# Attention scores on halves of TensorE's rows, and where their causal masks are added

## The chip, the cores and the metric

The kernel runs on one core of a Trainium2 chip. Its time is the device time of one execution in microseconds (us). Three runs of the kernel before took 1051.1, 1050.08 and 1046.13 us; their median is 1050.08.

A core has TensorE (PE in the profile, its weight loads PEld), VectorE (DVE), ScalarE (ACT) and GpSimd (POOL), each with its own queue, and SyncE (SP), which here only issues DMAs. The engines wait for each other by semaphores. TensorE writes to PSUM, eight banks of 128 partitions by 512 floats.

## The reference

Four sequences of 512 tokens with 128 channels go through two layers, each with an attention and a feed-forward part that read the same normalised input. What matters here are two causal softmax attentions with 16 heads: one of head size 8 in the first layer, and one of head size 4 inside the second layer's feed-forward part.

```python
# layer 0, attention (HD = 8)
add_mask = jnp.where(i[:, None] >= i[None, :], 0.0, NEG)
scores = jnp.einsum('bhqd,bhkd->bhqk', q, k) * SCALE + add_mask
attn = jax.nn.softmax(scores, axis=-1)
out = jnp.einsum('bhqk,bhkd->bhqd', attn, v)
...
# layer 1, inside the mixture of experts' block (HD = 4)
scores = jnp.einsum("bhqd,bhkd->bhqk", q, k) / jnp.sqrt(jnp.float32(HD))
scores = jnp.where(causal, scores, -jnp.inf)
attn = jax.nn.softmax(scores, axis=-1)
```

Beside them stand a layer norm, a gated feed-forward of 384, a hierarchical attention (512 tokens in blocks of 16, five levels) and eight experts of which two are chosen for a token.

## The kernel before

One program handles the four batches in turn. All order is written by hand: `batches` calls `junction`, `head` and `rest`, and each engine's block walks the same lists (`pieces_at`, `maxima_at`, `places_beside`, `ENDINGS`), so PE, VectorE and ScalarE agree on which piece comes when. `product_plan` gives each product of PE a PSUM place and counts its uses; PE waits until the place was drained, its reader until it was filled.

**Scores.** The query and key of a head are split into three bf16 parts each and stacked as rows, so that one bf16 matmul gives a product of nearly fp32 precision. A stack has 48 rows of these parts and two rows for the negated maxima (`MROW`), and fits a slot of 64 rows. Two heads, `r` = 0 and 1, share the 128 partitions of `ks`. In `qs` each head has its own 128 rows, with zeros in the half of the other head; so a matmul over 128 rows gives the scores of one head alone.

**Maxima.** For each head and each of four blocks of 128 queries, `scores_q` (line 1427) makes scores of that block against the keys up to it, 128 to 512 columns. A second matmul (line 1430) adds the causal mask `hidden` of the diagonal block through an identity. `row_maxima` (line 1173) on VectorE reduces the bank to one column of `maxima`. There are 16 heads x 4 blocks = 64 of them in each attention, 16 in a group `g` of four heads. After a group, PE transposes the maxima (`turn_maxima`, line 1436), VectorE splits them into two bf16 rows, and SP writes these rows into `qs` by DMA (line 660).

**Transposed scores, exponential, weighing.** `scores_k` (line 1446) makes the scores of 128 keys against the later queries for both heads of a step, less the maximum; a mask (line 1449) goes on each. ScalarE takes the exponential of both at once (line 850). `weigh` (line 1461) multiplies them by the values, four heads side by side in 32 columns each. A step is one block of keys of two heads; each attention has 32 steps.

**Where the maxima stand.** In each attention 32 maxima come ahead of the first step and 32 beside the first 16 steps, two a step. In layer 0 the ones ahead stand between experts' matmuls of the batch before (in the first batch they stand alone). In layer 1 they stand in the units of the hierarchical attention: unit `u` takes `MAX1_SHARE[u]` of them, the first half between its scores and its weighing, the others alternating with its projections. The first waits until the DMAs of the stack have landed (`stack_in`, lines 630 to 650).

**Banks.** Ahead of the steps, maxima in layer 0 rotate through three banks; beside the steps both attentions use two.

## Time and profile before

| | |
|---|---|
| median of three runs | 1050.08 us |
| the profiled execution, device time | 1050.26 us |
| its span | 1048.3 us |
| PE busy | 921.8 us, 88% of the span, 9448 instructions |
| PEld busy | 564.0 us, 54%, 9496 |
| DVE busy | 551.7 us, 53%, 1517 |
| ACT busy | 487.4 us, 46%, 906 |
| POOL busy | 92.3 us, 9%, 167 |
| chain that ended last | PE 66%, DVE 11%, SPq 8%, ACT 5%, issue 4%, DMA 3% |
| mean granted clock of TensorE | 0.967 of full speed |

Busy time is the union of an engine's instructions, from start to end. Matmuls are pipelined: a row's duration holds the latency too, and two rows may overlap. How long a matmul holds PE is read from the distance of two starts. In the groups by line, "(+3 forms)" means that shapes are mixed in a mean. An idle time has behind an arrow what ended it. The timeline merges rows that follow each other: "x8" stands for eight instructions.

A second view of the page shows 40 slices of the span, with PE's granted clock in tenths of full speed, which is 2.4 GHz:

```
PE   3487799999999979999999978999999987989787
DVE  4472244755683525664685434574667253565343
PEclk9699699999999989999999998999999998999899
```

### The profile page before, as it was taken

How to read it: one execution, taken by the hardware profiler on the slowest of the kernel's cores; microseconds unless marked ns; L12 is line 12 of the kernel's file. 1: busy time of each engine (PE TensorE's matmuls, PEld its weight loads, DVE VectorE, ACT ScalarE, POOL GpSimd, SP SyncE). 2: the span in 40 equal slices, each digit the busy share in tenths (PEclk: the TensorE clock that was granted, in tenths of full speed). 3: DMA queues.
4: the chain of work that ended last, by engine and by line, in shares of the span. 5: the costliest groups of instructions: out<-in, count | busy, mean ns of one | idle time of the engine just before them, and what ended most of it. 6: DMA issues, size and time to landing. Idle time of an engine off the chain costs nothing.

```text
span 1048.3 us, 22964 instructions
## 1 busy us (share of the span) xinstructions
PE 921.8 (88%) x9448; PEld 564.0 (54%) x9496; DVE 551.7 (53%) x1517; ACT 487.4 (46%) x906; POOL 92.3 (9%) x167
## 2 busy tenths in 40 slices
PE   3487799999999979999999978999999987989787
PEld 1144356565555556556554646646555555656554
DVE  4472244755683525664685434574667253565343
ACT  1144366643246356643425465654314545654321
POOL 4000210000000301000000210100000030100000
PEclk9699699999999989999999998999999998999899
DMA  7300010001200010000400020000210010000000
GB/s 252 132 3 18 17 26 3 2 2 24 39 2 2 25 43 3 3 2 3 61 1 2 1 57 13 3 2 2 42 21 3 2 37 22 3 3 2 1 0 11
DMA packets 22743, 23.30 MB, mean 22 GB/s; under 512 B 5232, under 2 KB 21488, under 8 KB 22128
## 3 DMA queue, kind: packets, MB, share of 16 engines
q1 hardware_dynamic: 21056, 20.19, 8.1%
q10 hardware_dynamic: 1584, 1.65, 0.5%
q8 instruction: 75, 1.23, 0.5%
q14 instruction: 28, 0.23, 0.1%
HBM read 9.24 MB, written 1.05 MB: 10 GB/s over the span
## 4 chain that ended last, share of the span: by engine, by line
PE 66%; DVE 11%; SPq 8%; ACT 5%; issue 4%; DMA 3%; POOL 1%; ACTq 0%; DVEq 0%; POOLq 0%
PE psum L1551 10%; PE psum L1461 8%; PE psum L1427 7%; SPq L650 7%; PE psum L1446 5%; DVE maxima L1173 5%; PE psum L1757 4%; PE psum L1697 4%; PE psum L1564 4%; PE psum L1500 3%; PE psum L1723 2%; PE psum L1703 2%; PE psum L1449 2%; PE psum L1430 2%; DVE wide L1270 2%
## 5 line engine op out<-in xcount | busy, mean ns | idle before, releaser
L1173 DVE TENSOR_REDUCE maxima<-psum 128x1 f32<-128x128 f32 (+3 forms) x512 | 230.1, 484 | 151.6 <-PE psum L1430 150.0
L850 ACT ACTIVATE probs<-psum 128x1024 f32<-128x1024 f32 (+3 forms) x256 | 174.0, 705 | 172.5 <-PE psum L1449 172.5
L1427 PE MATMUL psum<-ks,qs 128*128 128x128 bf16 (+3 forms) x512 | 148.2, 309 | 43.8 <-DMA ks<-parts 25.8
L1551 PE MATMUL psum<-hT,w_w 128*128 128x512 f32 x256 | 124.7, 610 | 3.8 <-DVE wide L1270 3.4
L1427 PEld LDWEIGHTS psum<-ks,qs 128*128 128x128 bf16 x512 | 49.8, 98 | 129.4 <-DVE maxima L1173 76.4
L1446 PE MATMUL psum<-qs,ks 128*128 128x256 bf16 (+3 forms) x512 | 109.8, 300 | 8.7 <-ACT probs L850 3.3
L1430 PE MATMUL psum<-hidden,ident_b 128*128 128x128 bf16 x512 | 109.5, 222 | 0.0
L1461 PE MATMUL psum<-probs,v_aug 128*32 128x512 f32 (+3 forms) x1024 | 95.2, 444 | 0.0
L995 ACT ACTIVATE a_bd<-sT 32x256 f32<-32x256 f32 x192 | 78.7, 410 | 2.5
L1564 PEld LDWEIGHTS psum<-w_w,wide 128*128 128x128 f32 x512 | 64.2, 192 | 24.0 <-issue 19.4
L1564 PE MATMUL psum<-w_w,wide 128*128 128x128 f32 x512 | 69.4, 279 | 3.7 <-issue 3.7
L1697 PE MATMUL psum<-xn1T,w_qkv 128*128 128x512 f32 x128 | 69.0, 649 | 3.9 <-DVE x L1087 3.9
L1449 PE MATMUL psum<-hidden,ident_b 128*128 128x128 bf16 x512 | 69.5, 219 | 0.0
L1551 PEld LDWEIGHTS psum<-hT,w_w 128*128 128x128 f32 x256 | 44.1, 193 | 44.7 <-issue 32.1
L1430 PEld LDWEIGHTS psum<-hidden,ident_b 128*128 128x128 bf16 x512 | 50.9, 99 | 20.2 <-issue 14.7
L1757 PE MATMUL psum<-a_bd,v_h 128*64 128x128 f32 (+3 forms) x1024 | 61.3, 263 | 0.0
L1449 PEld LDWEIGHTS psum<-hidden,ident_b 128*128 128x128 bf16 x512 | 47.4, 98 | 24.9
L1757 PEld LDWEIGHTS psum<-a_bd,v_h 128*64 128x64 f32 x1024 | 51.7, 141 | 9.3 <-issue 6.1
L1446 PEld LDWEIGHTS psum<-qs,ks 128*128 128x128 bf16 x512 | 40.2, 98 | 29.6 <-ACT probs L850 14.8
L1697 PE MATMUL psum<-coarse,w_qkv 128*128 128x256 f32 x128 | 44.3, 434 | 10.7 <-ACT v_h L970 9.8
L880 ACT ACTIVATE xn<-psum 128x512 f32<-128x512 f32 x32 | 19.1, 597 | 71.6 <-PE psum L1551 71.6
L782 POOL TENSOR_TENSOR s<-s,hmx 128x256 f32<-128x256 f32 x48 | 29.6, 617 | 257.3 <-DVE hmx L1357 257.3
(148 smaller groups left out, 1197.6 us busy)
## 6 DMA issues: line engine op xcount, KB each, us to landing
w_w<-in_w SPq DMA_DIRECT2D x3, 1024.0 KB, 8.3
qs<-parts SPq DMA_DIRECT2D x48, 64.0 KB
ks<-parts SPq DMA_DIRECT2D x48, 64.0 KB
w_qkv<-in_qkv SPq DMA_DIRECT2D x1, 1536.0 KB, 6.9
...
qs<-m_hi SPq DMA_DIRECT2D x64, 2.0 KB
```

The lines of the kernel that those rows point to most:

```text
L850: act.activation(probs[:, n % P_RING, :, 0:width], psum[:, k:k + R, 0:width], ACT.Exp, scale=(1.0 / HD0, 1.0 / HD1 ** 0.5)[a])\
L995: ins = act.activation(a_bd[rows, u % 2, :, rows], sT[rows, u % 2, :, :], ACT.Exp, scale=HDH ** -0.5)
L1173: dve.tensor_reduce(maxima[:, g % 2, at:at + 1], s, AX.X, ALU.max)\
L1427: pe.matmul(psum[:, k, 0:(t + 1) * P], qs[:, C * r + c, t * P:(t + 1) * P], ks[:, c, 0:(t + 1) * P], start=True, stop=True)
L1430: pe.matmul(psum[:, k, t * P:(t + 1) * P], ident_b[:, :], hidden[:, 0, :], start=False, stop=True, skip_group_check=True).then_inc(*ends(b ...
L1446: pe.matmul(psum[:, k + r, 0:N - kb * P], ks[:, c, kb * P:(kb + 1) * P], qs[:, C * r + c, kb * P:N], start=True, stop=True)
L1449: ins = pe.matmul(psum[:, k + r, 0:P], ident_b[:, :], hidden[:, 1, :], start=False, stop=True, skip_group_check=True)
L1461: ins = pe.matmul(psum[32 * j:32 * j + 32, k, kb * P:N], v_aug[:, kb, g * GH + j, :], probs[:, n % P_RING, r, 0:N - kb * P], start=(kb == ...
L1551: ins = pe.matmul(psum[:, k + i, :], w[("w1", "w3")[i]][:, e, fc * P:(fc + 1) * P], hT[:, :], start=True, stop=True)
L1564: ins = pe.matmul(psum[:, k, t * P:(t + 1) * P], wide[:, 2 * (e % 2) + fc, t * P:(t + 1) * P], w["w2"][:, e * FC1 + fc, :], start=(t == 0 ...
L1697: pe.matmul(psum[:, k, 0:n], lhs, rhs, start=True, stop=True).then_inc(*ends(b, *key))
L1757: ins = pe.matmul(to, v, rhs, start=(t == 0), stop=(level == LEVELS), skip_group_check=True)
```

## The change

The stacks of `qs` now lie in the rows of their own slot, as those of `ks` do, and `qs` has half the columns. Each score matmul covers the 64 rows of one slot, at both places (`scores_q`, `scores_k`). The transposed scores' masks go on as halves of 64 keys: an identity of 64 rows, once for keys 0 to 63 (64 columns) and once for keys 64 to 127 (128 columns), for each of the two heads. The maxima lose their mask matmul. VectorE's reduction becomes `tensor_tensor_reduce`, which adds the row `mask` (zeros, and the triangle at the end) to the scores, writes the sum back to PSUM and gives the maximum. The maxima alternate between the halves `r` = 0 and 1, each with its own order of query blocks. In layer 1 the units 5 to 12 take four maxima each, and the units before none.

```diff
@@ -72,7 +72,13 @@
 STEPS = T * GH // R
 OT_AT = 5
 MT_AT = 6
-TURN = (0, 3, 1, 2)
+TURN = ((0, 3, 1, 2), (3, 0, 2, 1))
+
+
+def place_of(i):
+
+    r, k = i % R, i // R
+    return r, k // T, TURN[r][k % T]
 LAG = 3
 MAXIMA = G * SOFT
 PAIRS = G * STEPS
@@ -81,7 +87,7 @@
 AHEAD, BESIDE_FROM = (2 * SOFT, 2 * SOFT), (0, 0)
-MAX1_SHARE = (0, 0, 0, 2, 3, 3, 3, 3, 3, 3, 4, 4, 4)
+MAX1_SHARE = (0, 0, 0, 0, 0, 4, 4, 4, 4, 4, 4, 4, 4)
 MAX_FROM, MAX_TO = 4, 6
 BANK, PLACES = 4, 12
...
@@ -427,11 +433,12 @@
-        zeros = sb("zeros", [P, N], BF16)
+        mask = sb("mask", [P, N + P], BF16)
+        ident_h = sb("ident_h", [P, 2, P], BF16)
...
@@ -451,7 +458,7 @@
-        qs = sb("qs", [P, H, N], BF16)
+        qs = sb("qs", [P, C, N], BF16)
...
@@ -626,14 +633,14 @@
-                    to = qs[SLOT * r + MROW:SLOT * r + MROW + 2, C * r:C * (r + 1), :]
-                    sp.dma_start(to, zeros[0:2 * C, :]).then_inc(stack_in[a][0], 16)
+                    to = qs[SLOT * r + MROW:SLOT * r + MROW + 2, :, :]
+                    sp.dma_start(to, mask[0:2 * C, 0:N]).then_inc(stack_in[a][0], 16)
...
@@ -708,14 +714,20 @@
         def _(pool):
             pool.memset(qs[:, :, :].rearrange("p h n -> p (h n)").bitcast(F32), 0.0).then_inc(setup_pool[0], 1)
             pool.memset(v_aug[:, :, :, :], 1.0).then_inc(setup_pool[0], 1)
+            pool.memset(ident_h[:, :, :], 0.0).then_inc(setup_pool[0], 1)
             pool.memset(a_bd[:, :, :, :], 0.0).then_inc(setup_pool[0], 1)
             pool.memset(coarse[:, :, 2 * P - BLOCK:2 * P], 0.0).then_inc(setup_pool[0], 1)
             pool.memset(hidden[:, :, :], 0.0).then_inc(setup_pool[0], 1)
-            pool.wait_ge(setup_pool[0], 5)
-            for k, sign in enumerate((-1, 1)):
-                pool.affine_select(out=hidden[:, k, :], in_=hidden[:, k, :], compare_op=ALU.is_ge, fill=NEG,
-                                   base=0, pattern=[[sign, P]], channel_multiplier=-sign)\
+            pool.memset(mask[:, N:N + P], 0.0).then_inc(setup_pool[0], 1)
+            pool.wait_ge(setup_pool[0], 7)
+            pool.affine_select(out=mask[:, N:N + P], in_=mask[:, N:N + P], compare_op=ALU.is_ge, fill=NEG,
+                               base=0, pattern=[[-1, P]], channel_multiplier=1).then_inc(setup_pool[0], 1)
+            for r in range(R):
+                to = hidden[SLOT * r:SLOT * r + SLOT, :, :]
+                pool.wait_ge(setup_pool[0], 8 + r)
+                pool.affine_select(out=to, in_=to, compare_op=ALU.is_ge, fill=NEG,
+                                   base=0, pattern=[[-SLOT, 2], [1, P]], channel_multiplier=-1)\
                     .then_inc(setup_pool[0], 1)
             pool.wait_ge(in_first[0], 16 * len(FIRST))
...
@@ -1093,7 +1105,7 @@
-            dve.memset(zeros[:, :], 0.0).then_inc(setup_dve[0], 1)
+            dve.memset(mask[:, 0:N], 0.0).then_inc(setup_dve[0], 1)
@@ -1101,6 +1113,12 @@
+            dve.wait_ge(setup_pool[0], 3)
+            for r in range(R):
+                rows = slice(SLOT * r, SLOT * r + SLOT)
+                for half in range(2):
+                    dve.tensor_copy(ident_h[rows, half, SLOT * half:SLOT * half + SLOT], w["ident"][rows, rows])\
+                        .then_inc(setup_dve[0], 1)
...
@@ -1166,12 +1184,12 @@
             def row_maxima(b, a, g, i):
-                t = TURN[i % T]
-                width, at = (t + 1) * P, i // T * T + t
+                r, cc, t = place_of(i)
+                width, at = (t + 1) * P, (r * (GH // R) + cc) * T + t
                 s = psum[:, bank(b, "smax", a, g, i), 0:width]
                 dve.wait_ge(*fill(b, "smax", a, g, i))
-                dve.tensor_reduce(maxima[:, g % 2, at:at + 1], s, AX.X, ALU.max)\
-                    .then_inc(*frees(b, "smax", a, g, i))
+                dve.tensor_tensor_reduce(s, s, mask[:, N + P - width:N + P], 1.0, NEG, ALU.add, ALU.max,
+                                         maxima[:, g % 2, at:at + 1]).then_inc(*frees(b, "smax", a, g, i))
             def negate_maxima(b, a, g):
@@ -1421,14 +1439,12 @@
             def scores_q(b, a, g, i):
-                r, cc, t = i // (SOFT // R), i // T % (GH // R), TURN[i % T]
+                r, cc, t = place_of(i)
                 c = g * GH // R + cc
                 k = product(b, "smax", a, g, i)
-                pe.matmul(psum[:, k, 0:(t + 1) * P], qs[:, C * r + c, t * P:(t + 1) * P],
-                          ks[:, c, 0:(t + 1) * P], start=True, stop=True)
-
-                pe.matmul(psum[:, k, t * P:(t + 1) * P], ident_b[:, :], hidden[:, 0, :], start=False, stop=True,
-                          skip_group_check=True).then_inc(*ends(b, "smax", a, g, i))
+                rows = slice(SLOT * r, SLOT * r + SLOT)
+                pe.matmul(psum[:, k, 0:(t + 1) * P], qs[rows, c, t * P:(t + 1) * P],
+                          ks[rows, c, 0:(t + 1) * P], start=True, stop=True).then_inc(*ends(b, "smax", a, g, i))
             def turn_maxima(b, a, g):
                 k = product(b, "mT", a, g)
@@ -1443,11 +1459,15 @@
                 if i == 0:
                     pe.wait_ge(*nth(m_in[g], b, 16 * M_DMAS * (a + 1)))
                 for r in range(R):
-                    pe.matmul(psum[:, k + r, 0:N - kb * P], ks[:, c, kb * P:(kb + 1) * P],
-                              qs[:, C * r + c, kb * P:N], start=True, stop=True)
-                for r in range(R):
-                    ins = pe.matmul(psum[:, k + r, 0:P], ident_b[:, :], hidden[:, 1, :], start=False, stop=True,
-                                    skip_group_check=True)
+                    rows = slice(SLOT * r, SLOT * r + SLOT)
+                    ins = pe.matmul(psum[:, k + r, 0:N - kb * P], ks[rows, c, kb * P:(kb + 1) * P],
+                                    qs[rows, c, kb * P:N], start=True, stop=True)
+                for half in range(2):
+                    n = SLOT * (half + 1)
+                    for r in range(R):
+                        rows = slice(SLOT * r, SLOT * r + SLOT)
+                        ins = pe.matmul(psum[:, k + r, 0:n], ident_h[rows, half, :], hidden[rows, half, 0:n],
+                                        start=False, stop=(half == 1), skip_group_check=True)
                 ins.then_inc(*ends(b, "st", a, g, i))
             def weigh(b, a, g, i):
```

The queue of PE in the first attention, double step behind `turn_maxima` of the first group. `L1427` and `L1430` (before) are maxima with masks, `L1446` and `L1449` transposed scores with masks, `L1461` the weighing. Before:

```order
L1427 MATMUL psum<-ks,qs 128x128
L1430 MATMUL psum<-hidden,ident_b 128x128
L1446 MATMUL psum<-qs,ks 128x384 x2
L1449 MATMUL psum<-hidden,ident_b 128x128 x2
L1427 MATMUL psum<-ks,qs 128x512
L1430 MATMUL psum<-hidden,ident_b 128x128
L1446 MATMUL psum<-qs,ks 128x384 x2
L1449 MATMUL psum<-hidden,ident_b 128x128 x2
L1427 MATMUL psum<-ks,qs 128x256
L1430 MATMUL psum<-hidden,ident_b 128x128
L1436 MATMUL psum<-w_ident,maxima 16x128
L1461 MATMUL psum<-probs,v_aug 32x512 x4
```

The same place of the changed kernel, where `L1446` is the maxima's matmul, `L1463` and `L1469` the transposed scores and their masks, and `L1481` the weighing:

```order
L1446 MATMUL psum<-ks,qs 128x256
L1463 MATMUL psum<-qs,ks 128x384 x2
L1469 MATMUL psum<-hidden,ident_h 128x64 x2
L1469 MATMUL psum<-hidden,ident_h 128x128 x2
L1446 MATMUL psum<-ks,qs 128x384
L1463 MATMUL psum<-qs,ks 128x384 x2
L1469 MATMUL psum<-hidden,ident_h 128x64 x2
L1469 MATMUL psum<-hidden,ident_h 128x128 x2
L1446 MATMUL psum<-ks,qs 128x384
L1452 MATMUL psum<-w_ident,maxima 16x128
L1481 MATMUL psum<-probs,v_aug 32x512 x4
```

The places of the maxima among the steps are the same; their masks are gone, the steps' masks are four instead of two, and the widths follow in another order.

The queue of PE in unit 3 and the start of unit 4 of the hierarchical attention. `w_qkv` marks projections, `rot,probs` (or `kT,qT`) a unit's scores, `a_bd,v_h` its weighing. Before:

```order
L1427 MATMUL psum<-ks,qs 128x128
L1430 MATMUL psum<-hidden,ident_b 128x128
L1757 MATMUL psum<-a_bd,v_h 64x128 x8
L1716 LDWEIGHTS ident_b
L1723 MATMUL psum<-rot,probs 32x32 x32
L1697 MATMUL psum<-coarse,w_qkv 128x256
L1427 MATMUL psum<-ks,qs 128x512
L1430 MATMUL psum<-hidden,ident_b 128x128
L1697 MATMUL psum<-coarse,w_qkv 128x256
L1703 MATMUL psum<-w_qkv,xn1T 128x256 x2
```

In the changed kernel unit 3 has no maxima; this is the first unit that has them, number 5, from its scores on:

```order
L1743 MATMUL psum<-rot,probs 32x32 x32
L1446 MATMUL psum<-ks,qs 128x128
L1446 MATMUL psum<-ks,qs 128x512
L1777 MATMUL psum<-a_bd,v_h 64x128 x8
L1717 MATMUL psum<-xn1T,w_qkv 128x512
L1446 MATMUL psum<-ks,qs 128x512
L1717 MATMUL psum<-xn1T,w_qkv 128x512
L1446 MATMUL psum<-ks,qs 128x128
L1717 MATMUL psum<-xn1T,w_qkv 128x512
L1446 MATMUL psum<-ks,qs 128x256
L1446 MATMUL psum<-ks,qs 128x384
L1777 MATMUL psum<-a_bd,v_h 64x128 x8
```

The first maximum of the layer, which waits for the stack, stood at the head of unit 3 and stands in unit 5 now. Two of a unit's four follow each other, and two stand alone between projections.

## Rows read from the trace of the kernel before

**Rows 1.** Windows: length; busy of PE, PEld, DVE, ACT, POOL; clock, DMA, GB/s.

```profile
280.00:301.00 21.00, 19.65 (x121) 11.79 (x119) 18.69 (x47) 4.20 (x7) 0.00 (x0) 1.00 0.01 2
301.00:322.00 21.00, 19.52 (x182) 10.20 (x186) 16.07 (x41) 11.47 (x17) 0.00 (x0) 1.00 0.01 2
322.00:338.00 16.00, 15.17 (x156) 7.52 (x148) 2.63 (x9) 11.16 (x18) 0.00 (x0) 1.00 0.01 3
384.60:394.00 9.40, 8.79 (x172) 6.61 (x175) 2.93 (x8) 3.97 (x10) 0.62 (x1) 0.74 0.01 2
480.00:494.00 14.00, 13.75 (x119) 9.40 (x118) 3.61 (x8) 5.51 (x11) 0.00 (x0) 1.00 0.01 4
```

**Rows 2.** Groups by line: busy, mean ns, idle before and its releasers.

```profile
L1173 DVE TENSOR_REDUCE maxima<-psum 128x1 f32<-128x128 f32 (+3 forms) x512 | 230.1, 484 | 151.6 <-PE psum L1430 150.0
...
L1427 PE MATMUL psum<-ks,qs 128*128 128x128 bf16 (+3 forms) x512 | 148.2, 309 | 43.8 <-DMA ks<-parts 25.8
...
L1427 PEld LDWEIGHTS psum<-ks,qs 128*128 128x128 bf16 x512 | 49.8, 98 | 129.4 <-DVE maxima L1173 76.4
...
L1173 DVE TENSOR_REDUCE maxima<-psum 128x1 f32<-128x128 f32 x128 | 36.3, 284 | 57.4 <-PE psum L1430 56.7
```

**Rows 3.** Timeline of F: start, us, engine, line, what, idle before.

```profile
301.50 0.59 PE L1446 MATMUL psum<-qs,ks 128*128 128x512 bf16 x2 [0.97 <-DVE maxima L1173]
...
308.33 0.85 PE L1461 MATMUL psum<-probs,v_aug 128*32 128x384 f32 x8
...
309.12 0.34 PE L1427 MATMUL psum<-ks,qs 128*128 128x384 bf16 x1
...
309.55 0.76 DVE L1173 TENSOR_REDUCE maxima<-psum 128x1 f32<-128x384 f32 x2 [0.58 <-PE psum L1430]
...
310.16 0.39 PE L1427 MATMUL psum<-ks,qs 128*128 128x512 bf16 x1 [0.32 <-DVE maxima L1173]
...
310.92 0.64 PE L1461 MATMUL psum<-probs,v_aug 128*32 128x256 f32 x8
...
311.50 0.34 PE L1427 MATMUL psum<-ks,qs 128*128 128x384 bf16 x1
...
322.38 0.34 PE L1427 MATMUL psum<-ks,qs 128*128 128x384 bf16 x1
```

**Rows 4.** Timeline of the first batch's stage E.

```profile
49.41 0.23 PE L1427 MATMUL psum<-ks,qs 128*128 128x128 bf16 x1 [0.20 <-DVE maxima L1173]
...
51.00 0.23 PE L1427 MATMUL psum<-ks,qs 128*128 128x128 bf16 x1 [0.21 <-DVE maxima L1173]
```

**Rows 5.** Timeline of VectorE in the sums of squares.

```profile
249.74 0.29 DVE L1134 CUSTOM_DVE_ANT_0 ao<-xn 128x128 f32<-128x128 f32 x1
...
249.95 0.08 DVE L1134 DVE_READ_ACCUMULATOR2_ANT rms<- 128x1 f32 x1
249.95 0.29 DVE L1134 CUSTOM_DVE_ANT_0 ao<-xn 128x128 f32<-128x128 f32 x1
```

**Rows 6.** First batch's units, waits; second batch's units, timeline.

```profile
PE psum L1427 <- DMA ks<-parts: 1.8, 1, 1.8
...
384.66 0.29 PE L1427 MATMUL psum<-ks,qs 128*128 128x128 bf16 x1 [4.60 <-DMA ks<-parts]
...
384.98 1.98 PE L1757 MATMUL psum<-a_bd,v_h 128*64 128x128 f32 x16
...
399.14 1.09 PE L1757 MATMUL psum<-a_bd,v_h 128*64 128x128 f32 x16
```

**Rows 7.** Timeline of PE where the tile shape changes.

```profile
397.07 1.08 PE L1697 MATMUL psum<-xn1T,w_qkv 128*128 128x512 f32 x2
...
398.08 0.76 PE L1723 MATMUL psum<-rot,probs 64*32 64x32 f32 x64
...
403.40 0.22 PE L1430 MATMUL psum<-hidden,ident_b 128*128 128x128 bf16 x1
...
403.55 1.09 PE L1757 MATMUL psum<-a_bd,v_h 128*64 128x128 f32 x16
```

11 lines of the change are left out of this document (5 added, 6 removed).

## The prediction

> **What bounds the kernel now.** I read the windows first, then the groups by line, then single stretches of the timeline. Names: S is one matmul of scores for a maximum (512 of them, 128 to 512 columns, mean 320), ST the two transposed score matmuls of a step, W the weighing (eight passes for two steps). A double step is two steps: S0, ST, S1, ST', S2, W, S3. All numbers are us.
>
> [rows 1] split one batch. 280 to 301 is stage E, 32 S ahead of attention 0 beside expert matmuls: PE and VectorE are both nearly full. 301 to 322 is F, the eight double steps that still carry S: PE 19.5 busy, VectorE 16.1 of 21. 322 to 338 is G0, steps without S. 480 to 494 is the end of the same part of attention 1 with its endings, G1 (463 to 494), where PE is full and ScalarE is not. From 384.6 PE runs at a granted clock of 0.74, after a wait of 4.60 for the stacked keys [rows 6].
>
> The groups [rows 2] say who waits: VectorE 150 for S, PE's weight load 76 for a maximum to free its bank, PE 25.8 for the DMA of keys. PE and VectorE wait for each other in turn, so neither busy share is the bound; F must be read as a loop. [rows 3]: S3 starts at 309.12, its reduction at 309.55, only then (0.55 later) can S1 start at 310.16, W starts at 310.92, S3 again at 311.50. That is 2.38 with a W of 256 columns. W costs 0.32 more with 512 columns, ST' more at greater width; F has eight of them in 20.9 (ST at 301.50 to the last S3 at 322.38), mean 2.61.
>
> **The change, part by part.** Its own execution took 1050.26 for a span of 1048.3, within 0.2 of the median 1050.08; the sum is made against 1050.26.
>
> (1) VectorE's price. A reduction becomes a masked reduce: the main instruction and an accumulator read. The trace has that pair on 128 columns in SBUF: main 0.29, next main 0.21 later, the read ending with the main [rows 5]. Reductions pace at four (1280 columns) in 1.59 where nothing else is in the way [rows 4]; a column costs 1.04 ns (mean 484 ns at a mean of 320 columns against 284 at 128 [rows 2]), 1280 of them 1.33, so 0.065 is over for each. The pair's 0.21 less 128 columns leaves 0.08. I take +0.015 each, a floor of 1.65 for four. No row here has this instruction reading and writing PSUM. Bounds: 0 more, or a second pass over the columns, +0.33 each. The nearest row is the pair itself, which reads SBUF twice and writes it, so I take the value near the low end.
>
> (2) PE's price. At clock 1.00 a column is 1/2.4 ns. Before, an S is 0.133 plus its mask 0.053; ST is 0.267 plus two masks 0.107. After, if the two row halves run at once: a pair of S on opposite halves is the wider one, mean 0.187 for two; ST is 0.133, masks 0.027+0.053. That the halves overlap is not shown by any row of 64x128 tiles. What is shown: W's eight passes of 384 columns (0.32 each alone) take 0.64 to stream [rows 3], four at once by columns; and 64 instructions on 64x32 tiles, alternating halves, take 0.76 [rows 7], 0.01 each. Bounds for a pair: 0.133 and 0.267; I take 0.133. For the masks, four weight loads could cost 0.055 each: 0.08 to 0.22; I take 0.12.
>
> The Trainium skill (TensorE: Matmul & The Clock Gate, section "Measured speedup vs the span model") has four row tiles at 3.07 times, not 4. At that efficiency a pair would be an estimated 0.17; over some 400 pairs that matter it would take about 10 us from the gain. The terms here stay at 0.133.
>
> (3) F. After, widths run 128, 512, 512, 128, 256, 384, 384, 256, so S3 is narrow. Loop through S1: S3 ready 0.28 after its start, reduction 0.36, 0.06 to S1; S1 0.19, second half of ST' 0.13, masks 0.12, S2 0.19, switch 0.10, W 0.535, switch 0.15: 2.11. Loop through S0 (its bank must be free for S2): 0.28, two reductions 0.70, 0.05, S2 0.19, 0.10, 0.535, 0.15: 2.0. They alternate with VectorE's floor of 1.65 and the m_hi, m_lo and normalise work between; I take 2.22. Saved: 0.39 x 8 x 8 stages = **-25**. What is late next is W in PE's order, then VectorE. Bounds: -61 (VectorE's floor), -10 (no overlap).
>
> (4) G0. ScalarE is busy 11.2 of 16, PE 15.2 [rows 1]: they wait for each other, about two groups of 8 a side. ScalarE's work, 5.6 of 8 a group, stays as the floor. Each of a group's eight ST is 0.11 shorter on the mean (0.374 to 0.25); all of them on the path are 0.9, and I take 0.75: x 2 groups x 4 batches = **-6** (0, if ScalarE's waits are W's alone, to -13, if they nearly go).
>
> (5) G1. PE full: 16 ST at -0.12 = -1.9 a batch, but four spread transposes and the output turns now stand between 64-row tiles, about 8 more switches of 0.1: -1.1, x 4 = **-4.5** (-8 to +4).
>
> (6) Units. A unit is about 5.5. No S before unit 5 instead of unit 3, so the first S comes some 11 after 380. The keys landed at 384.6, so they are there. PE's keys wait is 25.8 in all. 1.8 in the first batch's units and 4.6 in each other's go, 15.6; the remaining 10.2 is the first head's, unchanged [rows 2, 6]. Slow clock behind it: the same 16 passes took 1.98 against 1.09 [rows 6], with what follows 1.2, x 3 = 3.6. So -19.2. Who could be late instead: ScalarE, whose copies free the banks of the projections and which can catch up in today's wait; I allow +0.6 a batch (0 to 2). The later S stand alone between f32 projections of 128x128. Today both are 128x128. A switch of tile shape is seen in a projection's two passes of 0.43 from 397.07 to 397.93 and the 64x32 tiles at 398.08, 0.15, and mask 403.40 + 0.05 to 403.55, 0.10 [rows 7]. 14 such S: +0.25 -0.05 each = 2.8; seven adjacent pairs -1.3, the last four -0.4. +1.1 a batch. Units: -19.2 + 6.8 = **-12.5** (-19 to -3).
>
> The Trainium skill (TensorEngine Tiling (Array Packing), section "Key Properties") says that changing the tiling mode drains the engine. That speaks against this change. The gaps of 0.10 to 0.15 agree with it in size for column and mixed tiles; whether 64x128 against 128x128 counts as a change no row tells. Without that drain units, E and G1 would come out an estimated 20 us better.
>
> (7) E. PE loses 32 masks (1.7) and gains the overlap of 16 pairs (1.3), against 32 switches (3.2 to 4) round the 16 expert pieces; VectorE +0.5, and both are nearly full: +0.7 x 3 = **+2**. In the first batch VectorE paces E already: 0. Setup: four small copies ahead of the first statistics, **+0.5**; new POOL work ends ahead of the input's landing. DMAs keep number, size and order.
>
> Sum: -25 - 6 - 4.5 - 12.5 + 2 + 0.5 = -45.5; 1050.3 - 45.5 = **1005**.
>
> **The rivals.**
> - Weight loads of different halves go one after the other. For: the loads of today's masks follow in one queue. Against: the 64x32 tiles, each with a load of its own, at 0.01 an instruction. F's loop +0.15 (+9), G0 and G1 lose another 4: **1018**.
> - The halves don't overlap at all; the change doesn't do what it says. F keeps only the lost S masks and the narrow S3, -13; G0 +1, G1 +7; units -7.5; E and setup +4: **1042**.
> - Slower: the masked reduce on PSUM costs a second pass. Place: E and F, where VectorE paces. Four S then take 2.98. F +0.37 x 64 = +24; E 0.33 x 128 = +43; the rest -23: **1094**. It decides from about 0.2 more per S, where E and F lose what everything else gains. Against: the 0.21 pace of the pair in SBUF.
> - PE, now less full, is granted half the clock in the attention stages. PE's streams in a double step are then 2.6 + 0.25 against 2.61 today: F +15, G0 +12, G1 +10, rest -10: **1077**. Against: in the first batch's E, where S and masks stream about half the time, the clock rose to full (49.41 to 51.00 is at the fast rate) and stayed.
>
> **How the numbers follow.** Forecast 0.62 (own range 988 to 1022), weight loads 0.14, no overlap 0.10, masked reduce 0.08, clock 0.06. About 0.5% is what a measurement of this kernel can tell from no change. Faster: 0.62 + 0.14 + half of the third = 0.81; within 0.5%: 0.06, of the same third; slower 0.13. The range reaches from F near 1.95 a double step (985) to past no overlap (1044); 0.14 lies above and some below.
>
> **What would show it.** A step with a DVE row of the masked reduce at 128 and 512 columns near 0.29 and 0.69, its pair's pace at 0.21 + (columns - 128) x 1.05 ns; F at about 18 a stage instead of 20.9; two matmuls of ST starting under 0.02 apart; no wait for keys in any unit and clock 1.00 after it; gaps of 0.1 to 0.15 round lone S in units. Wrong if F stays above 20, if the masked reduce takes over 0.9 at 512, or if units and E grow by more than 3 a batch.

## The result, and the profile after

The changed kernel took 1037.58 us (median of four, 1035.62 to 1039.49) against 1050.15 (1046.13 to 1051.1): ratio 0.9887, 95% interval 0.9856 to 0.9919. It is 12.6 faster; 45 were forecast. Ratios, here and below, are of the means of the fast executions alone, and so differ a little from what the medians give. The profiled execution took 1037.95 for a span of 1035.8.

From the page of the kernel after: instructions busy, the granted clock in 40 slices, the chain by engine, and groups (busy, mean ns of one, idle before).

```profile
span 1035.8 us, 23484 instructions
...
PE 899.0 (87%) x9448; PEld 520.1 (50%) x9496; DVE 574.5 (55%) x2033; ACT 484.1 (47%) x906; POOL 91.1 (9%) x170
...
PEclk9679699999989999989998999988999999989899
...
PE 67%; DVE 17%; ACT 7%; issue 4%; POOL 2%; SPq 1%; DMA 1%; ACTq 0%; DVEq 0%; POOLq 0%
...
L1191 DVE CUSTOM_DVE_ANT_0 psum<-psum,mask 128x128 f32<-128x128 f32 (+3 forms) x512 | 241.1, 512 | 102.5 <-PE psum L1446 98.7
L1446 PE MATMUL psum<-ks,qs 64*128 64x128 bf16 (+3 forms) x512 | 136.9, 325 | 49.2 <-DVE maxima L1191 35.0
...
L1191 DVE DVE_READ_ACCUMULATOR2_ANT maxima<- 128x1 f32 x512 | 72.1, 141 | 0.0
```

L1446 is S now, L1463 ST, L1469 its masks, L1481 W, L1191 the masked reduce. Of the 25.8 that PE waited for the keys' DMA before S [rows 2], 9.3 is left, all of it ahead of the first batch's first S; VectorE is 17% of the chain where it was 11%; the clock has 8s in slices of the attention stages that had 9s.

The stages are cut by the same instructions in both traces: F from a batch's first ST to its last S, G0 or G1 from there to the last ST, the units from the last W of attention 0 to the first ST of attention 1, E (which here includes what lies ahead of it; the first batch's E is in the last row) from the last W of attention 1 to the next batch's first ST. A row gives the length and, behind the slash, the granted clock.

| stage | before, each batch | after, batch 1, 2, 3, 4 | sum of the differences | forecast |
|---|---|---|---|---|
| F, attention 0 | 20.9 / 1.00 | 21.33/0.79, 21.09/0.84, 21.08/0.84, 19.32/1.00 | -0.7 | -25 for both F |
| F, attention 1 | 21.4 / 1.00 | 21.05/0.92, 21.07/0.90, 21.11/0.90, 21.09/0.90 | -1.2 | |
| G0 | 15.33, 14.26, 14.26, 14.65 / 1.00 | 13.36/1.00 in all | -5.1 | -6 |
| G1 | 25.09 / 1.00 | 25.95/0.93, 25.96/0.93, 27.42/0.88, 25.97/0.93 | +5.0 | -4.5 |
| units | 99.6 / 0.90, then 102.2 / 0.97 | 98.41/0.90, 98.06, 98.27, 98.14 / 0.99 | -13.4 | -12.5 |
| E | 57.32 / 1.00 | 58.23 / 1.00 | +2.7 | +2 |
| the rest, with the first batch's E | | | +0.1 | +0.5 |

Two stages missed, F by 23 and G1 by 9.5. The first batch's E, from its first S to its first ST, takes 16.1 at 0.50 instead of 14.9 at 0.81, but begins 0.9 earlier, so little of that shows in the last row. Windows of the kernel after (length; busy PE, PEld, DVE, ACT, POOL; clock, DMA share, GB/s): F of batches 2 and 4, the stretch at the start of the first, G1 of batches 2 and 3.

```profile
300.49:321.58 21.09, 18.27 (x188) 8.60 (x190) 17.47 (x71) 11.20 (x17) 0.00 (x0) 0.84 0.01 2
786.84:806.16 19.32, 15.92 (x189) 7.67 (x190) 17.18 (x71) 11.11 (x17) 0.00 (x0) 1.00 0.01 3
...
303.00:308.50 5.50, 5.29 (x40) 2.58 (x40) 3.18 (x15) 2.11 (x3) 0.00 (x0) 0.50 0.01 1
...
455.41:481.37 25.96, 24.62 (x256) 16.63 (x254) 12.35 (x37) 11.01 (x16) 2.48 (x3) 0.93 0.01 2
697.98:725.40 27.42, 26.08 (x256) 16.87 (x254) 12.35 (x37) 11.01 (x16) 2.49 (x3) 0.88 0.01 1
```

The first two rows are the same instructions in two batches: 1.77 apart, and the longer one has TensorE at 1.2 GHz for some 6.8 (302 to 309). Against [rows 1] TensorE is busy 15.9 of 19.3 instead of 19.5 of 21, so the halves do take work off it.

The loop of F at full clock, timeline of the kernel after (start, us, engine, line, what, idle before):

```profile
793.10 0.85 PE L1481 MATMUL psum<-probs,v_aug 128*32 128x384 f32 x8
...
793.58 0.14 DVE L1191 DVE_READ_ACCUMULATOR2_ANT maxima<- 128x1 f32 x1
793.58 0.73 DVE L1191 CUSTOM_DVE_ANT_0 psum<-psum,mask 128x512 f32<-128x512 f32 x1
...
794.23 0.14 DVE L1191 DVE_READ_ACCUMULATOR2_ANT maxima<- 128x1 f32 x1
794.23 0.33 DVE L1191 CUSTOM_DVE_ANT_0 psum<-psum,mask 128x128 f32<-128x128 f32 x1
794.43 0.28 PE L1446 MATMUL psum<-ks,qs 64*128 64x256 bf16 x1 [0.31 <-DVE maxima L1191]
...
795.09 0.60 DVE L1191 CUSTOM_DVE_ANT_0 psum<-psum,mask 128x384 f32<-128x384 f32 x1
...
795.56 0.64 PE L1481 MATMUL psum<-probs,v_aug 128*32 128x256 f32 x8
```

W to W is 2.46 here, and VectorE works nearly all of it (17.18 of 19.32 over the stage). A reduction of 512 columns is followed by its accumulator read 0.65 after its start (793.58 to 794.23), and the score that waits for its bank starts 0.20 after the read does (794.43).

### The profile page after: what moved, and what is told of

It is laid out like the page before. It is cut to its first block, busy times and chain, and to the rows that moved or that the text cites. A ratio compares the mean times of both kernels' runs of the same rounds, so it can differ in the third digit from the quotient of the medians.

```text
span 1035.8 us, 23484 instructions
## 1 busy us (share of the span) xinstructions
PE 899.0 (87%) x9448; PEld 520.1 (50%) x9496; DVE 574.5 (55%) x2033; ACT 484.1 (47%) x906; POOL 91.1 (9%) x170
## 3 DMA queue, kind: packets, MB, share of 16 engines
q10 hardware_dynamic: 1584, 1.65, 0.6%
HBM read 9.24 MB, written 1.05 MB: 10 GB/s over the span
## 4 chain that ended last, share of the span: by engine, by line
PE 67%; DVE 17%; ACT 7%; issue 4%; POOL 2%; SPq 1%; DMA 1%; ACTq 0%; DVEq 0%; POOLq 0%
PE psum L1571 11%; PE psum L1481 9%; DVE psum L1191 8%; PE psum L1446 7%; PE psum L1717 6%; PE psum L1584 4%; PE psum L1777 4%; PE psum L1743 3%; PE psum L1520 3%; PE psum L1463 3%; PE psum L1723 2%; PE psum L1511 2%; PE psum L1490 2%; PE psum L1469 2%; ACT a_bd L1007 1%
## 5 line engine op out<-in xcount | busy, mean ns | idle before, releaser
L1191 DVE CUSTOM_DVE_ANT_0 psum<-psum,mask 128x128 f32<-128x128 f32 (+3 forms) x512 | 241.1, 512 | 102.5 <-PE psum L1446 98.7
L1446 PE MATMUL psum<-ks,qs 64*128 64x128 bf16 (+3 forms) x512 | 136.9, 325 | 49.2 <-DVE maxima L1191 35.0
L1446 PEld LDWEIGHTS psum<-ks,qs 64*128 64x128 bf16 x512 | 41.7, 94 | 170.7 <-DVE maxima L1191 88.6
L1481 PE MATMUL psum<-probs,v_aug 128*32 128x512 f32 (+3 forms) x1024 | 103.9, 479 | 0.5
L1463 PE MATMUL psum<-qs,ks 64*128 64x256 bf16 (+3 forms) x512 | 94.0, 321 | 11.0 <-ACT probs L862 6.8
L1469 PE MATMUL psum<-hidden,ident_h 64*128 64x64 bf16 (+1 forms) x1024 | 79.4, 211 | 0.0
L1584 PEld LDWEIGHTS psum<-w_w,wide 128*128 128x128 f32 x512 | 64.1, 192 | 25.8 <-issue 23.0
L1469 PEld LDWEIGHTS psum<-hidden,ident_h 64*128 64x128 bf16 x1024 | 66.1, 99 | 12.9 <-issue 2.7
L1191 DVE DVE_READ_ACCUMULATOR2_ANT maxima<- 128x1 f32 x512 | 72.1, 141 | 0.0
L892 ACT ACTIVATE xn<-psum 128x512 f32<-128x512 f32 x32 | 19.1, 597 | 73.3 <-PE psum L1571 73.3
L1369 DVE TENSOR_TENSOR s<-psum,w_band 128x256 f32<-128x256 f32 x48 | 20.3, 423 | 58.0 <-PE psum L1743 58.0
L892 ACT ACTIVATE wide<-psum 128x512 f32<-128x512 f32 x32 | 19.0, 594 | 67.2 <-PE psum L1571 67.2
```

Of the source, the lines that this page charges most:

```text
L892: act.activation(esilu[fc], psum[:, bank(b, "ehid", e, fc), :], ACT.Silu)\
L1191: dve.tensor_tensor_reduce(s, s, mask[:, N + P - width:N + P], 1.0, NEG, ALU.add, ALU.max, maxima[:, g % 2, at:at + 1]).then_inc(*frees(b, ...
L1446: pe.matmul(psum[:, k, 0:(t + 1) * P], qs[rows, c, t * P:(t + 1) * P], ks[rows, c, 0:(t + 1) * P], start=True, stop=True).then_inc(*ends(b ...
L1463: ins = pe.matmul(psum[:, k + r, 0:N - kb * P], ks[rows, c, kb * P:(kb + 1) * P], qs[rows, c, kb * P:N], start=True, stop=True)
L1469: ins = pe.matmul(psum[:, k + r, 0:n], ident_h[rows, half, :], hidden[rows, half, 0:n], start=False, stop=(half == 1), skip_group_check=True)
L1481: ins = pe.matmul(psum[32 * j:32 * j + 32, k, kb * P:N], v_aug[:, kb, g * GH + j, :], probs[:, n % P_RING, r, 0:N - kb * P], start=(kb == ...
```

## The experiments

Theory 1 at the start: the granted clock falls in F and G1 because TensorE has less to do, and the masked reduce is dearer than forecast. Rival A: the masked reduce alone. Rival B: the 64-row tiles and their switches. Each run stood on one chip with runs of the kernel before; the ratio is to those. Executions of one kernel spread over several us here, and stage lengths come from one profiled execution of each. In e2, e3, e8, e11 and e12 that was the shortest one, so their stages look a little better than the median.

### The maxima's mask: by which engine, and the clock

**e1**: the kernel after with `tensor_reduce`, and the mask as two 64-row matmuls behind each S:

```diff
-                dve.tensor_tensor_reduce(s, s, mask[:, N + P - width:N + P], 1.0, NEG, ALU.add, ALU.max,
-                                         maxima[:, g % 2, at:at + 1]).then_inc(*frees(b, "smax", a, g, i))
+                dve.tensor_reduce(maxima[:, g % 2, at:at + 1], s, AX.X, ALU.max)\
+                    .then_inc(*frees(b, "smax", a, g, i))
...
+                for half in range(2):
+                    ins = pe.matmul(psum[:, k, t * P + SLOT * half:(t + 1) * P], ident_h[rows, half, :],
+                                    beyond[rows, half, SLOT * half:P], start=False, stop=(half == 1),
+                                    skip_group_check=True)
```

> The kernel after, with the maxima by the plain reduction again and their mask by TensorE again, as two matmuls on the 64 rows of the score (128 and 64 columns). Theory 1 (TensorE, less full, is granted half the clock in F and G1, and the masked reduce adds about 0.05 a step on VectorE): both causes go, the granted clock is 1.00 in every F and G1, F falls from 21.1 to about 18.5, G1 from 26.0 to about 24.5; total 1018 (1012 to 1026). Rival A (only the masked reduce costs, the clock is harmless): F 19.5, total 1025 to 1030. Rival B (64-row tiles and their switches cost, neither of the two): 1037 or more.

Measured 1040.18 (ratio 0.9913, 0.9896 to 0.9931): not faster than the kernel after. The expectation of 1018 fell, and the total lies where rival B had put it.

**e2**: the kernel after, with these mask matmuls added and nothing taken away.

> The kernel after with the masked reduce kept, and TensorE's two mask matmuls on every score for a maximum added all the same (the mask is then added twice, which changes nothing in the maxima). It has strictly more work on TensorE than the kernel after and the same on VectorE. Theory 1, clock: the granted clock stays at 1.00 in F, F falls from 21.1 to 19.3 to 19.6, total 1028 to 1033, faster than the kernel after. Rival A (VectorE alone): 1038 to 1045, no faster than the kernel after, since work was only added.

Measured 1053.62 (ratio 1.0045, 1.0028 to 1.0062); its profiled execution, 1047.4, was the shortest of eight. Both expectations of the total missed. Windows of F in batch 2, e1 and then e2:

```profile
305.12:324.91 19.79, 17.67 (x248) 9.52 (x249) 16.21 (x41) 11.19 (x17) 0.00 (x0) 1.00 0.01 2
```

```profile
306.71:327.28 20.57, 17.78 (x248) 9.59 (x248) 17.57 (x71) 11.14 (x17) 0.00 (x0) 1.00 0.01 3
```

In this one stage theory 1 holds: e2 has only more work than the kernel after, its clock stays at 1.00 and F is 0.5 shorter (20.57 for 21.09). Where the kernel after keeps its clock, in batch 4, its F is the shorter one (19.32). Elsewhere the added matmuls cost more than that: E 58.9 a batch for 58.2, F of attention 1 21.2 to 22.5. e1 against e2 prices VectorE's instruction with all else equal: 0.78 a stage of F, so 0.024 a maximum. And e1 kept its clock in the later F0 but lost it in all four G1 (26.0 to 27.5 at 0.87 to 0.93).

**e3**: the kernel before with the masked reduce alone, scores on 128 rows.

> The kernel before with the masked reduce alone: scores stay on 128 rows, TensorE's mask of the maxima goes, nothing else changes. It prices VectorE's instruction apart from the tile shape. Theory 1: VectorE paces E and F more than before by 0.05 a step and a bank comes free 0.06 later, TensorE saves 0.05 a step, which it waits anyway: 1050 to 1056. Rival A (the masked reduce explains the whole miss of F, 23 us): 1065 or more. Rival: it costs nothing, TensorE's saving counts: 1044 or less.

Measured 1051.84 (ratio 1.0016, 0.9993 to 1.0039). F is 20.34 and 20.83 at full clock instead of 20.88 and 21.38, E is unchanged, and three of four G1 fall to 0.94 (26.5 to 26.7 for 25.09). Taking the mask from TensorE gains a little; the clock takes it back. The first batch's E stays at 0.50 here, with scores on 128 rows, where the kernel before had 0.81. Rival A is out: it explains nothing like 23.

### The table of the units

**e4**: the kernel before with `MAX1_SHARE = (0, 0, 0, 0, 0, 4, 4, 4, 4, 4, 4, 4, 4)` and nothing else.

> The kernel before with only the new table of how many maxima each unit takes. Theory 1 (the wait for keys, 4.6 a batch and 1.8 in the first, and the slow clock behind it go by this table alone; the stages say that units gave 13.4 of the 12.6 gained): 1035 to 1038, the same as the kernel after. Rival (the 64-row tiles carry a good part of the gain): 1042 or more.

Measured 1034.69 (ratio 0.9862, 0.9843 to 0.9881). One line of the change gives 15.6, more than the whole of it. Units of batch 2, first of this run, then of the kernel after:

```profile
337.79:434.36 96.57, 89.79 (x1330) 60.26 (x1342) 48.89 (x132) 58.01 (x127) 16.15 (x33) 1.00 0.08 20
```

```profile
336.28:434.34 98.06, 90.68 (x1296) 58.76 (x1309) 49.73 (x164) 58.00 (x126) 15.92 (x33) 0.99 0.08 20
```

102.30 falls to 96.57: the wait of 4.60 and the slow clock behind it [rows 6] go, 5.3 to 5.7 in each later batch. The 64-row scores between the units' other tiles, less the masks that TensorE no longer adds, then cost 1.5.

This run shows one thing more, which bears on theory 1. TensorE keeps all its work and its 128-row tiles here, and yet two of its four G1 lose the clock, which the kernel before kept in all four. G1 of batches 1 and 2:

```profile
212.79:240.76 27.97, 26.80 (x228) 19.03 (x225) 12.34 (x35) 11.11 (x16) 2.49 (x3) 0.88 0.01 1
455.76:480.90 25.14, 23.97 (x229) 17.62 (x226) 12.24 (x35) 10.92 (x16) 2.49 (x3) 1.00 0.00 1
```

So neither thinner tiles nor less work is needed for G1 to lose its clock.

**e15**: the kernel after with the old table, that is all of the change but this line.

> The kernel after with the old table of how many maxima each unit takes: the change of tile shapes, masks and alternation without the table. Theory (the table alone gave 15.6, everything else costs about 3): 1053 (1050 to 1057), not faster than the kernel before. Rival (table and tile shape need each other): 1045 or less.

Measured 1062.62 (ratio 1.0119, 1.0098 to 1.0139): slower than before by 12.3, and dearer than the sum of the single edits said (1053). Both expectations missed. The table is worth 25 in the kernel after and 15.6 in the kernel before. A window of e15 in the units of batch 2:

```profile
383.00:394.00 11.00, 9.51 (x102) 6.36 (x108) 2.61 (x8) 3.69 (x9) 0.62 (x1) 0.54 0.09 27
```

The wait for the keys is as long as before (4.45), but the half clock that goes with it lasts from 383.9 to 394.2 instead of 382.6 to 389.4, and F of attention 1 falls to 0.81 (21.8) in the three later batches.

### Filling TensorE, by 64 rows and by 128

**e5**: the kernel after, every second ST of F issued twice into the same banks.

> The kernel after, in which the two transposed score matmuls of every second step that has scores for maxima beside it (F) are issued twice into the same banks: 64 more matmuls pairs in all, no work less, nothing else changed. Theory 1 (TensorE, waiting more, is granted half the clock in F, at its edge and in G1): the clock stays at 1.00 in F, F0 of the later batches falls from 21.1 to 19.3 to 19.8, the end of the units and G1 gain with it; total 1026 to 1033. Rival (the clock in F does no harm or doesn't depend on how full TensorE is): 1038 to 1043, slower than the kernel after by what was added.

Measured 1037.81 (ratio 0.9829, 0.9773 to 0.9886). The half-clock stretch of F of attention 0 halves in the later batches (20.7 to 20.8 at 0.92 for 21.09 at 0.84), but F of attention 1 has more of it in two batches (21.4 at 0.85), and three G1 fall to 0.87. The median is that of the kernel after, with executions from 1031.2 to 1039.2: the filling moved the stretches instead of ending them, and the 1026 to 1033 of theory 1 did not come.

**e6**: as e5, and in the first batch's E each S issued three times.

> As the run before this one, and in the first batch's stage E, where TensorE waits for VectorE, each of the 32 score matmuls is issued three times. Theory 1: the clock rises to 1.00 within that stage as it did in the kernel before, the first batch's E and F, 38.9 together after and 38.2 before, fall to about 35.5; total 2 to 4 less than the run before this one. Rival (VectorE alone sets that stage): no difference, or 1 to 2 more.

Measured 1042.21 (ratio 0.9888, 0.9834 to 0.9942), 4 more. The clock of that stage did not rise at all, against the expectation, so two more kernels ask the same of it. **e9** issues S three times there with 128-row scores (kernel before with table and masked reduce). **e12** is the kernel after, without the filling of F, with each of the three issues (`times` is 3 in that stage) accompanied by one of the same width on the other 64 rows, into a bank not in use:

```diff
+                for j in range(times):
+                    if times > 1:
+                        other = slice(SLOT * (1 - r), SLOT * (1 - r) + SLOT)
+                        pe.matmul(psum[:, 6 + r, 0:(t + 1) * P], qs[other, c, t * P:(t + 1) * P],
+                                  ks[other, c, 0:(t + 1) * P], start=True, stop=True)
+                    ins = pe.matmul(psum[:, k, 0:(t + 1) * P], qs[rows, c, t * P:(t + 1) * P],
+                                    ks[rows, c, 0:(t + 1) * P], start=True, stop=True)
```

> The kernel with the table and the masked reduce alone (scores for maxima on 128 rows, half of them zero), and in the first batch's stage E each of its 32 score matmuls issued three times. The same filling with 64-row tiles kept TensorE busy 19.2 of 23.4 and left the clock at 0.50. Theory 2 (the granted clock goes by how much of the array a matmul uses, its rows among it, also where they hold zeros; not by how long TensorE is busy): the clock rises to 1.00 within the stage, some 8 to 10 after it began, and it lasts 17 to 19. Rival (only busy time counts, and the 64-row run failed for another reason, or masks with their weight loads are what raises it): it stays at 0.50 here too, and the stage lasts about 23.

> The kernel after, and in the first batch's stage E each score is issued three times, each time with a matmul of the same width on the other 64 rows beside it, which writes to a bank not in use. Theory 2: with both halves of the rows at work the array is as full as with 128-row tiles; the clock rises to 1.00 within the stage, which lasts 17 to 19. Rival (64-row tiles count for little however many run at once): it stays at 0.50 and the stage lasts 23 or more.

Windows of 10 us in that stage: the kernel after, e6, e9, e12.

```profile
47.00:57.00 10.00, 7.04 (x22) 2.07 (x21) 9.90 (x45) 0.00 (x0) 0.00 (x0) 0.50 0.00 1
```

```profile
50.00:60.00 10.00, 9.42 (x48) 3.90 (x47) 7.52 (x31) 0.00 (x0) 0.00 (x0) 0.50 0.01 2
```

```profile
47.00:57.00 10.00, 9.30 (x59) 4.45 (x57) 9.36 (x41) 0.00 (x0) 0.00 (x0) 1.00 0.01 2
```

```profile
46.00:56.00 10.00, 9.27 (x121) 4.67 (x117) 9.07 (x38) 0.00 (x0) 0.00 (x0) 1.00 0.01 2
```

TensorE is busy 93 to 94% in the last three. With 64-row tiles one after the other it stays at 1.2 GHz to the end of the stage; with 128 rows, half of them holding zeros, it is at 2.4 GHz from 46.7, with both halves at work from 44.9. The fair comparison is at the same clock: a stretch of e6 that brought no rise, and those of e9 and e12 that end with the rise.

```profile
55.00:60.00 5.00, 4.99 (x26) 1.92 (x25) 3.92 (x18) 0.00 (x0) 0.00 (x0) 0.50 0.00 1
```

```profile
41.67:46.67 5.00, 4.78 (x19) 2.54 (x21) 2.44 (x11) 0.00 (x0) 0.00 (x0) 0.50 0.00 0
```

```profile
41.50:44.92 3.42, 3.42 (x28) 1.69 (x30) 1.50 (x5) 0.00 (x0) 0.00 (x0) 0.50 0.00 0
```

TensorE of e6 is busy without a gap for five us and stays at 1.2 GHz until 70.0; that of e9 had a gap and rose. So theory 1 was too simple. Theory 2: the grant follows how much of the array the matmuls use, rows among it, and not only how long TensorE is busy. The totals are 1031.44 (e9, ratio 0.9793, 0.9747 to 0.9839) and 1040.27 (e12, ratio 0.9891, 0.9849 to 0.9934): from its first S to the first ST the stage lasts 19.3 and 19.1, just over what was expected, against 22.0 in e6 and 16.1 in the kernel after without filler: the filler costs more there than the clock gives.

### Tile shapes one by one

**e7**: the kernel with the table alone, plus ST and its masks by 64-row halves.

> The kernel before with the new table of how many maxima each unit takes, and the transposed scores and their masks as 64-row halves as in the kernel after; the scores for maxima stay on 128 rows with the plain reduction and TensorE's mask. Theory 1: G0 gives its 0.9 a batch (14.27 to 13.4), F about 0.3, E and the units stay as with the table alone (57.3 and 96.7), since no 64-row score stands between other tiles there; 1034.7 - 6 = 1029 if the clock holds (1026 to 1033). Rival (TensorE, less full, loses the clock here too, in G1 above all): 1035 to 1040.

Measured 1037.99 (ratio 0.9837, 0.9780 to 0.9894). Its six executions are two of 1029.4 and 1030.7 at a mean clock of 0.975, and four of 1038.0 to 1038.5 at 0.964: the same instructions, 8 us apart, and the clock is the only difference on record. The profile is one of the short ones. There G0 is 13.59 for 14.27, G1 24.65 for 25.09 in the two batches where the clock holds, F 21.20 for 20.89: halves of ST gain where no S stands between them and lose 0.3 a stage where one does.

**e8**: the kernel before with the table and the masked reduce.

> The kernel before with the new table and the masked reduce alone. With the clock held, the run with the masked reduce alone gave F 20.34 and 20.83 instead of 20.88 and 21.38 and nothing elsewhere: 1034.7 - 4.3 = 1030. Theory 1 (what is saved on TensorE is given back by more stretches at half clock, 0.956 against 0.967 on the whole before): 1034 to 1037. Rival (the clock is chance and does not follow from the masks): 1029 to 1031.

Measured 1030.54 (ratio 0.9790, 0.9737 to 0.9843): the rival's range, not that of theory 1. In its profile one G1 of four loses the clock, but that is the shortest execution (1025.8 at a mean clock of 0.967; the others 0.955 to 0.962). In the profile of e9, whose instructions behind the first batch's E are the same, all four do (26.7 to 28.1 at 0.88 and 0.94). e8 beats the kernel after by 7 and shows what 64-row S with alternation cost: with the same table and the same VectorE instruction, units are 95.5 here and 98.1 there, E 57.30 and 58.23, 3.5 a later batch (in the first, units 97.5 and 98.4).

**e11**: the kernel after without alternation.

```diff
-    r, k = i % R, i // R
-    return r, k // T, TURN[r][k % T]
+    r, k = divmod(i, SOFT // R)
+    return r, k // T, TURN[0][k % T]
```

> The kernel after, in which the maxima no longer alternate between the head halves: all eight of one half and then all eight of the other, with the one order of widths of the kernel before. It prices the third part of the change. Theory (in F the scores wait for VectorE one by one, so neighbours on opposite halves hardly run at once; what counts is which width stands at W): F at full clock 19.3 to 19.8, E 0.2 to 0.5 longer a batch, total 1037 to 1042. Rival (the pairs' overlap is worth what the prediction took, 0.13 a pair in F and E): E and F together 2 or more longer a batch, total 1046 or more.

Measured 1070.04 (ratio 1.0201, 1.0156 to 1.0245); the profile is of the shortest execution, 1058. My expectation missed by about 30. F of its batch 4:

```profile
794.70:823.44 28.74, 26.65 (x189) 10.65 (x190) 17.86 (x72) 11.65 (x17) 0.00 (x0) 0.54 0.01 2
```

The same instructions took 21.3 at 0.92 in batches 2 and 3. E grows by 0.4 a batch, as expected; most of the rest of the 20 in this profile is clock: this F0 (+9.4), F of attention 1 down to 0.81 (+1.4 in batches 2 and 3), G1 down to 0.87 to 0.88 in all. Alternation is worth little at a given clock (from the weighing of 384 columns to the last S, 13.06 with it and 13.39 without, both at full clock) and much in clock.

### Versions that keep the gains

**e10**: e8, with ST by halves in the steps that have no S (G0, G1).

> A version meant to beat all: the new table, the masked reduce on 128-row scores, and the transposed scores as 64-row halves only in steps that have no score for a maximum beside them (G0 and G1). From the runs before: G0 -0.65 and G1 -0.45 a batch against the kernel with table and masked reduce (14.21 and 25.15), F, E and the units unchanged (20.34, 20.63, 57.3, 95.5): 1030.5 - 4.4 = 1026 (1023 to 1029). Rival (theory 2: G1 on 64-row tiles loses the clock in every batch, +1.4 each): 1031 to 1034.

**e13**: the same in G0 alone.

> As the version with table, masked reduce and halves of the transposed scores without maxima, but the halves in attention 0 alone (G0), the 128-row form in G1. Theory 2 (the overlapped halves of G1 are what lost its clock in every batch there, 0.87, against one batch of four with the 128-row form): G0 13.53, G1 back to 25.15 with 0 to 2 falls in four batches; total 1026 to 1029. Rival (G1's clock falls from what stands before it, not from its own tiles): G1 stays at 27.1, total 1030 to 1031.

**e14**: e13, and in the first batch's E the plain reduction with TensorE's 128-row mask.

> As the run before this one, and in the first batch's stage E alone the maxima by the plain reduction with TensorE's 128-row mask, as in the kernel before. Theory 2: the mask matmuls put the array back to enough work, the clock rises within that stage as in the kernel with the table alone, which had 15.5 for E and 22.3 for F against 18.1 and 21.5 at half clock with the masked reduce; here E 15.5 to 16.5, F 20.3 to 21.5, so 1.5 to 3.5 off the total of the run before. Rival (VectorE's instruction or the table sets that stage, not the clock): E 17.3 or more, total the same.

G1 of e10 in batch 2, of e13 in batch 2, and of e7 in batch 3:

```profile
450.72:477.84 27.12, 25.78 (x256) 16.89 (x254) 12.52 (x37) 11.01 (x16) 2.49 (x3) 0.87 0.01 2
```

```profile
452.33:478.92 26.59, 25.30 (x224) 18.34 (x223) 12.46 (x37) 11.00 (x16) 2.49 (x3) 0.94 0.01 2
```

```profile
694.95:719.59 24.64, 23.30 (x258) 15.91 (x256) 12.25 (x35) 10.95 (x16) 2.49 (x3) 1.00 0.01 2
```

e10 took 1029.33 (ratio 0.9784, 0.9747 to 0.9822), between its two expectations. G0 fell to 13.53 as expected, but all four G1 ran at 0.87 and 27.1 instead of the 24.65 their instructions need. e13 took 1027.93 (ratio 0.9795, 0.9770 to 0.9820), inside its range; yet three of its G1 ran at 0.94 with the 128-row form. With e4 and e9, this makes what stands before G1 a cause of its own. That the halves add to it (0.87 for 0.94) is seen in e10 alone, and not in e7, whose G1 with halves ran at 0.93 and 1.00; the form's part is not shown. e14 took 1026.67 (ratio 0.9767, 0.9744 to 0.9791): from its first S to the first ST the first batch's E takes 14.8 for 15.8 (e8), and its mean clock rose from 0.50 to 0.83, by mask matmuls and the plain reduction. F behind it stayed at 21.4. e14 has the best median; its interval overlaps those of e10 and e13 and lies wholly below those of the kernel after and of the table alone, so it beats both kernels of the case; against e13 its gain of 1.3 (1.5 to 3.5 were expected) is not clear of the spread.

## Why the prediction missed

It forecast 1005 and 1037.6 came. Of its own sum:

**The masked reduce (1).** The durations came as forecast: 321 ns at 128 columns and 714 at 512, for 0.29 and 0.69. The pace did not. Back to back in the first batch's E, the next main instruction starts 0.25, 0.38, 0.52 and 0.65 after one of 128, 256, 384 and 512 columns:

```profile
50.48 0.73 DVE L1191 CUSTOM_DVE_ANT_0 psum<-psum,mask 128x512 f32<-128x512 f32 x1
...
51.13 0.33 DVE L1191 CUSTOM_DVE_ANT_0 psum<-psum,mask 128x128 f32<-128x128 f32 x1
...
51.38 0.47 DVE L1191 CUSTOM_DVE_ANT_0 psum<-psum,mask 128x256 f32<-128x256 f32 x1
51.76 0.14 DVE L1191 DVE_READ_ACCUMULATOR2_ANT maxima<- 128x1 f32 x1
...
52.35 0.60 DVE L1191 CUSTOM_DVE_ANT_0 psum<-psum,mask 128x384 f32<-128x384 f32 x1
52.87 0.14 DVE L1191 DVE_READ_ACCUMULATOR2_ANT maxima<- 128x1 f32 x1
```

Four take 1.80, where 1.65 was taken and 1.59 measured for the plain form [rows 4]: +0.05 each, not +0.015. The price had come from a pair in SBUF with a read of 0.08 or so inside the main instruction's time [rows 5]; with operands in PSUM the read takes 0.14 and starts together with the next main instruction.

**The halves (2).** Right. Two ST of 512 columns run in the time of one:

```profile
328.71 0.39 PE L1463 MATMUL psum<-qs,ks 64*128 64x512 bf16 x2
```

**F (3): the step that failed most, 23 of the 33.** The mechanism was right in direction and sized wrong, and the clock was left out. At full clock F is 19.32 after (attention 0) and 19.88 (attention 1, an estimate from the one batch of e5 at 0.99, which carries e5's filling), 1.55 shorter than before where 3.1 was forecast: 2.41 a double step in attention 0 for 2.22. VectorE is nearly full there: [rows 1] had it busy 16.1 of F's 21, so 2.0 a double step, and after the change it is 17.18 of 19.32, 2.15. The prediction set only the four reductions (1.65) against the path, named the m_hi, m_lo and normalise work between them, and gave that no number. The dearer instruction itself is a small part: e1 against e2 puts it at 0.78 a stage, where 32 times 0.015, 0.48, was in the sum. A bank also comes free later than taken: the score starts 0.85 after the start of a reduction of 512 columns (793.58 to 794.43) for 0.75. That is 12.8 over eight stages; no run splits it further. The other 10.3 are half-clock stretches: 2.0, 1.8, 1.8 and 0 in attention 0 (against 19.32) and 1.2 in each F of attention 1 (against 19.88).

**G0 (4)**: -5.1 for -6; the total is right in part by luck. The two middle batches gave 0.9 each where 1.5 was forecast, and the first and last gave 2.0 and 1.3.

**G1 (5)**: +5.0 for -4.5, outside its bounds. At full clock the halves gain 0.45 a batch (24.65 for 25.09, e7), 1.8 in all instead of 4.5; the clock takes 1.3, 1.3, 2.8 and 1.3, together 6.7. That the grant could fall was priced as a rival and not in the bounds of this term. It is not the tiles' doing alone: e4 and e9 lose it in G1 with 128-row tiles.

**Units (6)**: -13.4 for -12.5, and both parts stood as forecast: e4 gives 5.3 to 5.7 a batch for the wait and the slow clock (4.6 + 1.2), and the 64-row scores take 1.5 of it (forecast 1.7 with the allowance). **E (7)**: +0.9 a batch for +0.7; in the first batch, where nothing was forecast, E took 1.2 longer, at a clock of 0.50 throughout. A lone S between projections, first in the kernel after, then with 128 rows in e8:

```profile
391.84 1.12 PE L1717 MATMUL psum<-xn1T,w_qkv 128*128 128x512 f32 x2
392.89 0.39 PE L1446 MATMUL psum<-ks,qs 64*128 64x512 bf16 x1
393.21 1.13 PE L1717 MATMUL psum<-xn1T,w_qkv 128*128 128x512 f32 x2
```

```profile
391.55 0.27 PE L1430 MATMUL psum<-ks,qs 128*128 128x256 bf16 x1
391.66 1.02 PE L1697 MATMUL psum<-xn1T,w_qkv 128*128 128x512 f32 x2
392.52 0.33 PE L1430 MATMUL psum<-ks,qs 128*128 128x384 bf16 x1
```

A lone S of 512 columns on 64 rows streams 0.21 at full clock and holds the next projection off for 0.32 (392.89 to 393.21); one of 256 columns on 128 rows streams 0.11 and holds it off for 0.11 (391.55 to 391.66). Ahead of S the projection's passes take 1.05 for 0.86 (391.66 to 392.52). So a lone 64-row S costs 0.19 before and 0.11 behind it, 0.30 where 0.25 was taken. The Trainium skill (TensorEngine Tiling (Array Packing), section "Key Properties") says that a change of tiling mode drains the engine; the trace agrees: 64x128 against 128x128 has gaps that 128x128 against itself has not. e8 against the kernel after bounds what they cost at 11.6 in units and E (0.9, 2.6, 2.7 and 2.7 in the units, 0.9 in each of three E), where the prediction estimated 20 with G1; its own terms for these switches add up to more, about 27 (14 lone S at 0.25, 0.8 in G1 and 3.2 in E a batch). Two more slips in it enter no sum: 0.04 over 400 pairs is 16, not 10, and the rows of W give 0.42, not 0.32, from 256 to 512 columns (0.79 and 0.58 for 384 and 256 [rows 3]).

**The rivals.** The one on the clock, at 0.06, came true in part: stretches of 3 to 7 in most F and G1, worth 17.0 together, not all of the attention stages. The argument against it failed: it pointed to the first batch's E, where the clock had risen with the masks and 128-row tiles that this change removes; after it, that very stage stays at 0.50, as it does with 128-row tiles without masks (e8) and with 64-row tiles and masks (e1). The Trainium skill (TensorE: Matmul & The Clock Gate, section "Part 1: The HAM clock gate") says that the grant follows how busy the engine has been; the trace agrees only in part: e6, busy 4.99 of 5 at 1.2 GHz, kept that clock, and e9, busy 4.78 of 5, left it, so in this stage the rows in use count as well. Serial weight loads and halves that don't overlap are ruled out by the timeline (both ST start together); a second pass on PSUM is ruled out by the 714 ns.

The account: 12.8 (F's size) + 2.7 (G1's size) + 17.0 (clock) = 32.5 of the 33. How much of F goes to its size and how much to the clock rests in attention 1 on the estimate of 19.88; the sum doesn't.

**What stays open.** Why one batch keeps its clock in F and another, with the same instructions, does not, and what before G1 decides about it (e4, e9, e13). The size of the clock's loss is measured; that the thinner tiles cause it is shown in the first batch's E alone. For F, e2 and e11 support it; for G1, e4 and e9 speak against it as the only cause; and no run in F or G1 held everything equal except the rows.
